# The high part of u read by TensorE in place, as the leading 16 bits of each fp32 word, instead of from a tile that ScalarE casts

## The chip, the cores and the metric

The kernel runs on one core of one Trainium2 chip. The metric is the device time of one launch in microseconds (us); each time named here is a median of runs or belongs to the one profiled execution, and the text says which. The engines are TensorE (PE; its weight loads are listed apart as PEld), VectorE (DVE), ScalarE (ACT), GpSimd (POOL) and SyncE (SP), which issues the DMAs.

## The reference

The input is 8 sequences of 2048 tokens with 256 channels, fp32. Two sublayers follow each other, each with a residual and a layer norm.

```
x = layernorm(x + attn(x))          # token shift, K V R projections, a decayed recurrence, a gate, Wo
x = layernorm(x + ffn(x))
ffn: h = layernorm(x) * g1 + b1n
     u = gelu(h @ ternary(w1).T + b1)          # 256 -> 1024
     out = (layernorm(u) * g2 + b2n) @ ternary(w2).T + b2    # 1024 -> 256
```

Only the second matmul of the feed-forward part is touched. Its left operand is u, the output of the gelu.

## The kernel before

The 16384 tokens are cut into 32 tiles of 512 tokens (four per sequence). Each engine runs its own list of steps, and step i works on several tiles at once: the recurrence of tile i, the output projection of tile i-1, the up projection and gelu of tile i-2, the down projection of tile i-3 and the last layer norm of tile i-4. The first steps, the steps 5 to 28 (a hardware loop over sequences) and the last steps are the same functions; in the first and last ones those that have no tile are left out. Steps 32 to 34 thus have no recurrence: they only drain tiles 29, 30 and 31. The order of the work is written out by hand for each engine, and semaphores are the only link between engines.

TensorE does in a step, in this order: the K, V and R projections (`kvr`, L284), half of the down projection (`down`, L355 to L359), the transposes of the normed rows `hn` (`turn_h`, L294), the other half of `down`, the output projection (`att`, L305), and the up projection in three parts (`up`, L337 and L339), with two small sums of squares between them (`square_rows` L315, `sums` L324).

The up projection writes eight banks' worth of values in turn into three PSUM banks; ScalarE takes each through the gelu (`gelus`, L481) into the fp32 tile `u`, 128 partitions x 8 x 512. For the down projection u is split in two 16-bit parts: `u_hi` is bf16, cast from u by ScalarE in two instructions of 128x2048 (`high_u`, L507), and `u_lo` is fp16, the difference u - u_hi, made by VectorE in two instructions (`low_u`, L680). `down` then loads 128x128 pieces of u_hi and u_lo as weights: for each of 4 groups of tokens and 8 chunks, u_hi with w2_hi, u_hi with w2_lo and u_lo with w2_hi, so 96 loads and 96 matmuls a tile, 64 of the loads from u_hi.

ScalarE's list of a step ends with: gelus 0 to 2, the copy of the square rows (L468), gelus 3 and 4, `high_u` of the first half, gelu 5, `copy_sums` (L474, which writes `sq_tok`), gelus 6 and 7, `high_u` of the second half. VectorE's list of a step has `low_u` of the first half as its last entry; `low_u` of the second half comes early in the next step, behind the first scan of the recurrence. GpSimd's list of a step has `rs_ln2` (L878 to L891), which begins with the wait for `sq_tok`, then `rs_ln1` (L853 to L859) and `norm_h` (L867), which makes `hn` for the transposes of the next step.

Because u_hi is a tile of its own, the gelus of a tile overwrite u as soon as both `low_u` of the tile before are done (L478).

Of the kernel before, what the change touches and what calls it, by code (L numbers as in the profile page):

```python
# [34 lines left out]
BF16 = mybir.dt.bfloat16  # L35
F16 = mybir.dt.float16
ALU = mybir.AluOpType
ACT = mybir.ActivationFunctionType
AX = mybir.AxisListType

P = 128
TOK = 512
Q = TOK // P
# [8 lines left out]
def build(nc, x_in, x_by_channel, Wk, Wv, Wr, Wo, time_decay, time_first, mix_k, mix_v, mix_r,  # L52
# [4 lines left out]
    FC = F // P  # L57
# [8 lines left out]
    with ExitStack() as ctx:  # L66
        def sb(name, shape, dtype=F32):
            return ctx.enter_context(nc.sbuf_tensor(name, shape, dtype))
# [4 lines left out]
        def sem(name):  # L73
            return ctx.enter_context(nc.semaphore(name))
# [41 lines left out]
        hT_hi = sb("hT_hi", [P, KC, TOK], BF16)  # L116
        hT_lo = sb("hT_lo", [P, KC, TOK], F16)
        u = sb("u", [P, FC, TOK])
        u_hi = sb("u_hi", [P, FC, TOK], BF16)
        u_lo = sb("u_lo", [P, FC, TOK], F16)  # L120
        usq = sb("usq", [P, FC, TOK])
        sqrow = sb("sqrow", [P, TOK])
# [42 lines left out]
        mv1_done = sem("mv1_done"); rs1_step = sem("rs1_step"); rs1_done = sem("rs1_done"); shift1_done = sem("shift1_done")  # L165
        x1_done = sem("x1_done"); hn_done = sem("hn_done")
        ht_ready = sem("ht_ready")
        up_ready = sem("up_ready"); u_done = sem("u_done"); usq_done = sem("usq_done"); hi_done = sem("hi_done"); lo_done = sem("lo_done")
        w2_hi_done = sem("w2_hi_done"); w2_done = sem("w2_done")
        down_ready = sem("down_ready"); proj_done = sem("proj_done")  # L170
        rs2_step = sem("rs2_step"); rs2_done = sem("rs2_done")
# [6 lines left out]
        flat_u, flat_usq = (a[:].rearrange("p c t -> p (c t)") for a in (u, usq))  # L178
        w1_raw, w1_pos = flat_u[:, 0:FC * H], flat_u[:, FC * H:2 * FC * H]
        w2_raw, w2_pos = flat_usq[:, 0:FC * H], flat_usq[:, FC * H:2 * FC * H]  # L180
        w2_tern = x1c[:, 1:3].rearrange("p j q h -> p (j q) h")
        w2_full = w2_raw.rearrange("p (c h) -> p c h", c=FC)
        mean_row = z_tok[:, 0, :]
# [2 lines left out]
        def here(i):  # L186
            return not isinstance(i, int) or 0 <= i < NT

        def later(i):
            return not isinstance(i, int) or i > 0  # L190

        def at(i, n):
            return isinstance(i, int) and i == n
# [237 lines left out]
        def _(act):  # L431
            def values(i, j, h):
                n = KC * i + h
                act.wait_ge(v_ready, n + 1)
                if later(i - 1):
                    act.wait_ge(rwkv_done, i - 1)
                act.activation(vh[:, h, j % 2, 1:TOK + 1], kvr_ps[:, 1, :], ACT.Copy).then_inc(v_done, 1)  # L437
                act.wait_ge(r_ready, n + 1)
                act.activation(tr[:, j % 2, h, :], kvr_ps[:, 2, :], ACT.Tanh, scale=0.5).then_inc(tr_done, 1)

            def clamps(i, h):
                n = KC * i + h
                act.wait_ge(dlt_done, n + 1)
                if later(i):
                    act.wait_ge(rwkv_done, i)
                act.activation(e1[:, h, :], dlt[:, h, :], ACT.Relu).then_inc(relu_done, 1)  # L446
                act.activation(e2[:, h, :], dlt[:, h, :], ACT.Relu, scale=-1.0).then_inc(relu_done, 1)  # L447

            def weights(i):
                act.wait_ge(relu_done, 4 * (i + 1))  # L450
                act.activation(e12[:], e12[:], ACT.Exp, scale=-1.0).then_inc(e_done, 1)  # L451

            def high_h(i):
                if later(i):
                    act.wait_ge(up_ready, FC * i)
                for c in range(KC):
                    act.wait_ge(ht_ready, KC * i + c + 1)
                    act.activation(hT_hi[:, c, :], up_ps[:, c, :], ACT.Copy, scale=g1w[:, 0, c:c + 1]).then_inc(split_hi, 1)  # L458

            def ln_den(i):  # L460
                act.wait_ge(den_done, KC * (i + 1))
                act.activation(hist[:, :, LOGDEN, 1:TOK + 1], hist[:, :, DEN, 1:TOK + 1], ACT.Ln).then_inc(ln_done, 1)

            def copy_rows(i):
                act.wait_ge(sq_ready, i + 1)
                if later(i):
                    act.wait_ge(sums_ready, i)
                act.activation(sqrow[:], kvr_ps[:, SQ_BANK, :], ACT.Copy).then_inc(sq_copied, 1)  # L468
# [6 lines left out]

            def gelus(i, f0, f1):
                if later(i):
                    act.wait_ge(lo_done, 2 * i)  # L478
                for f in range(f0, f1):
                    act.wait_ge(up_ready, FC * i + f + 1)  # L480
                    act.activation(u[:, f, :], up_ps[:, f % UP, :], ACT.Gelu, bias=b1f[:, f:f + 1]).then_inc(u_done, 1)  # L481
# [14 lines left out]
            def copy_down(i, q):  # L496
                if later(i):
                    act.wait_ge(z_done, Q * i)
                act.wait_ge(down_ready, Q * i + q + 1)
                act.activation(proj[:, q, :], row_ps[:, q % 2, 0:H + 1], ACT.Copy).then_inc(proj_done, 1)  # L500

            def high_u(i, part):
                f = slice(part * FC // 2, (part + 1) * FC // 2)
                if later(i):
                    act.wait_ge(down_ready, Q * i)
                act.wait_ge(u_done, FC * i + FC // 2 * (part + 1))
                act.activation(u_hi[:, f, :], u[:, f, :], ACT.Copy).then_inc(hi_done, 1)  # L507

            def squares(i, part):
                f = slice(part * FC // 2, (part + 1) * FC // 2)  # L510
                if later(i):
                    act.wait_ge(sq_ready, i)
                act.wait_ge(u_done, FC * (i + 1))
                act.activation(usq[:, f, :], u[:, f, :], ACT.Square).then_inc(usq_done, 1)  # L514
# [8 lines left out]
            def weight_abs():  # L523
                act.wait_ge(ld_w12, 16 * 2)
                act.activation(w1_pos, w1_raw, ACT.Abs, accum_out=wabs[:, 0:1]).then_inc(w_abs, 1)
                act.activation(w2_pos, w2_raw, ACT.Abs, accum_out=wabs[:, 1:2]).then_inc(w_abs, 1)
                act.wait_ge(ld_ffn, 16 * 7)
                act.activation(wo[:], wo[:], ACT.Copy, scale=0.25).then_inc(wo_done, 1)
# [11 lines left out]
            def step(i, j):  # L540
                if here(i):
                    values(i, j, 0)
                if at(i, 0):
                    weight_abs()
                if here(i):
                    clamps(i, 0)
                    values(i, j, 1)
                    clamps(i, 1)
                    act.preload_act_table_set("natural_log_exp_and_others")
                    weights(i)  # L550
                if here(i - 3):
                    copy_down(i - 3, 0)
                    if at(i, 3):
                        act.wait_ge(w2_done, 1)
                    squares(i - 3, 0)
                    copy_down(i - 3, 1)
                if here(i):
                    ln_den(i)
                    act.preload_act_table_set("gelu_and_others")  # L559
                if here(i - 2):  # L560
                    if at(i, 2):
                        act.wait_ge(ln_cols, 1)
                    high_h(i - 2)
                if here(i - 3):
                    copy_down(i - 3, 2)
                if here(i):
                    persists(i)
                if here(i - 3):
                    copy_down(i - 3, 3)
                if here(i):  # L570
                    gammas(i)
                if here(i - 3):
                    squares(i - 3, 1)
                if here(i - 4):
                    z_end(i - 4)
                if at(i, 1):
                    weight_scales()
                if here(i - 2):
                    if at(i, 2):
                        act.wait_ge(b1_done, 1)  # L580
                    gelus(i - 2, 0, 3)
                if here(i - 3):
                    copy_rows(i - 3)
                if here(i - 2):
                    gelus(i - 2, 3, 5)
                    high_u(i - 2, 0)
                    gelus(i - 2, 5, 6)
                if here(i - 3):
                    copy_sums(i - 3)
                if here(i - 2):  # L590
                    gelus(i - 2, 6, FC)
                    high_u(i - 2, 1)
                if at(i, 2):
                    act.wait_ge(w2_centred, 1)
                    act.activation(w2_hi[:, :, 0:H], w2_full, ACT.Copy).then_inc(w2_hi_done, 1)
# [7 lines left out]
        def _(v):  # L603
# [72 lines left out]

            def low_u(i, part):
                f = slice(part * FC // 2, (part + 1) * FC // 2)
                v.wait_ge(hi_done, 2 * i + part + 1)
                v.tensor_tensor(u_lo[:, f, :], u[:, f, :], u_hi[:, f, :], ALU.subtract).then_inc(lo_done, 1)  # L680

            def residual(i, j):
# [284 lines left out]
```

## Time and profile before

| | |
|---|---|
| median of 3 runs (lowest to highest) | 1264.6 us (1264.19 to 1264.61) |
| the profiled execution | 1262.99 us |
| its span, first to last instruction | 1261.2 us |
| mean granted TensorE clock | 0.971 of 2.4 GHz |
| busy: PE / PEld / DVE / ACT / POOL | 1155.0 / 713.0 / 1076.2 / 983.4 / 522.9 us |

PE is busy for 92% of the span, DVE for 85%, ACT for 78%. Matmuls are pipelined, so their durations overlap; the time from the start of one to the start of the next says what one costs. The span has three parts: the start (weights are prepared and the pipeline fills), a long regular middle with one step after the other, and the drain of the last tiles from about 1162 us on.

### The profile page before, as it was taken

The numbers are of one execution on the slowest core, as the hardware profiler recorded it, in microseconds if no ns is written. First come the engines' busy times: TensorE is split into PE (matmuls) and PEld (weight loads), VectorE is DVE, ScalarE is ACT, GpSimd is POOL, SyncE is SP. The second block draws the span as 40 slices with busy tenths as digits, with TensorE's granted clock in tenths as the row PEclk, the third lists the DMA queues.
The fourth block names the chain that finished last, engine by engine and source line by source line (L and its number), as shares of the span: only waits on it lengthen the run. The fifth ranks groups of instructions, "written<-read, shape, count | busy, mean of one in ns | idle before, by whom it ended". The sixth has DMA issues, their size and how long they took to land.

```text
span 1261.2 us, 19765 instructions
## 1 busy us (share of the span) xinstructions
PE 1155.0 (92%) x6466; PEld 713.0 (57%) x6466; DVE 1076.2 (85%) x1692; ACT 983.4 (78%) x1304; POOL 522.9 (41%) x693
## 2 busy tenths in 40 slices
PE   5456899999999999999999999999999999999774
PEld 2233566655666665555666665556666665566553
DVE  6776899999999999999999999999999999997441
ACT  4454788888988888888888888889888888888553
POOL 2023055543344555533344555433345554333341
PEclk9677999999999999999999999999999999999996
DMA  8001101111111011111111111111110111000000
GB/s 271 0 1 34 34 17 51 51 49 36 51 50 50 18 49 50 50 33 50 50 50 35 32 50 50 37 46 50 50 46 21 50 50 34 17 18 17 18 17 34
DMA packets 47028, 54.11 MB, mean 43 GB/s; under 512 B 3600, under 2 KB 38544, under 8 KB 46992
## 3 DMA queue, kind: packets, MB, share of 16 engines
q1 hardware_dynamic: 46992, 53.66, 13.6%
q8 instruction: 19, 0.31, 0.1%
q14 instruction: 17, 0.14, 0.0%
HBM read 36.88 MB, written 16.78 MB: 43 GB/s over the span
## 4 chain that ended last, share of the span: by engine, by line
PE 53%; ACT 19%; issue 13%; DVE 6%; POOL 3%; ACTq 0%; DVEq 0%; POOLq 0%
PE kvr_ps L284 24%; PE up_ps L337 8%; PE up_ps L339 8%; PE row_ps L305 5%; PE kvr_ps L315 5%; ACT e L451 5%; DVE hist L618 3%; ACT hT_hi L458 3%; ACT L559 3%; ACT hist L485 2%; PE kvr_ps L324 2%; ACT proj L500 1%; ACT e L446 1%; ACT e L447 1%; POOL hn L867 1%
## 5 line engine op out<-in xcount | busy, mean ns | idle before, releaser
L284 PE MATMUL kvr_ps<-mixed,wkvr 128*128 128x512 f32 x768 | 343.6, 604 | 48.9 <-DVE dlt L612 37.1
L355 PE MATMUL row_ps<-w_hi,u_hi 128*128 128x257 f16 x1024 | 282.5, 276 | 12.4 <-DVE u_lo L680 11.6
L878 POOL TENSOR_SCALAR rs<-proj 128x4 f32<-128x4 f32 x32 | 47.7, 1492 | 573.7 <-ACT sq_tok L474 573.7
L359 PE MATMUL row_ps<-w_hi,u_lo 128*128 128x257 f16 x1024 | 280.1, 274 | 0.0
L357 PE MATMUL row_ps<-w_lo,u_hi 128*128 128x256 f16 x1024 | 278.2, 272 | 0.0
L284 PEld LDWEIGHTS kvr_ps<-mixed,wkvr 128*128 128x128 f32 x768 | 145.4, 193 | 231.5 <-issue 179.2
L337 PE MATMUL up_ps<-hT_hi,w_tern 128*128 128x512 bf16 x512 | 195.1, 381 | 0.4 <-ACT u L481 0.4
L339 PE MATMUL up_ps<-hT_lo,w_tern 128*128 128x512 f16 x512 | 194.7, 380 | 0.0
L481 ACT ACTIVATE u<-up_ps,b1f 128x512 f32<-128x512 f32 x256 | 163.5, 686 | 28.7 <-PE up_ps L339 27.7
L680 DVE TENSOR_TENSOR u_lo<-u,u_hi 128x2048 f16<-128x2048 f32 x64 | 146.3, 2286 | 31.5 <-ACT u_hi L507 31.5
L305 PE MATMUL row_ps<-wo,rwkv 128*128 128x256 f32 x512 | 126.4, 391 | 9.6 <-ACT proj L500 9.6
L668 DVE SCALAR_TENSOR_TENSOR mixed<-diff,tcol,xT 128x512 f32<-128x512 f32 x192 | 132.1, 744 | 0.7 <-POOL diff L846 0.6
L507 ACT ACTIVATE u_hi<-u 128x2048 bf16<-128x2048 f32 x64 | 122.0, 1906 | 2.9
L514 ACT ACTIVATE usq<-u 128x2048 f32<-128x2048 f32 x64 | 121.6, 1900 | 0.0
L609 DVE TENSOR_TENSOR_SCAN hist<-td,hist,kvr_ps 128x512 f32<-128x512 f32 x64 | 81.9, 1280 | 44.8 <-PE kvr_ps L284 44.7
L867 POOL TENSOR_SCALAR hn<-x_tok,rs 128x256 f32<-128x256 f32 x128 | 115.3, 912 | 9.0 <-POOL rs L859 9.0
L355 PEld LDWEIGHTS row_ps<-w_hi,u_hi 128*128 128x128 bf16 x1024 | 99.5, 97 | 33.9 <-issue 13.2
L357 PEld LDWEIGHTS row_ps<-w_lo,u_hi 128*128 128x128 bf16 x1024 | 101.4, 99 | 22.2 <-issue 9.6
L305 PEld LDWEIGHTS row_ps<-wo,rwkv 128*128 128x128 f32 x512 | 92.3, 189 | 37.8 <-ACT proj L500 25.2
L359 PEld LDWEIGHTS row_ps<-w_hi,u_lo 128*128 128x128 f16 x1024 | 98.7, 96 | 15.3
L437 ACT ACTIVATE vh<-kvr_ps 128x512 f32<-128x512 f32 x64 | 38.2, 597 | 88.1 <-PE kvr_ps L284 88.1
L618 DVE TENSOR_TENSOR_SCAN hist<-e,hist 128x512 f32<-128x512 f32 x64 | 78.7, 1270 | 30.2 <-ACT e L451 30.2
(114 smaller groups left out, 1962.0 us busy)
## 6 DMA issues: line engine op xcount, KB each, us to landing
x_tok<-in_hidden SPq DMA_DIRECT2D x32, 512.0 KB, 3.3
out<-z_tok SPq DMA_DIRECT2D x32, 512.0 KB, 3.3
xT<-in_hidden_by_channel SPq DMA_DIRECT2D x48, 256.5 KB, 4.2
xT<-in_hidden_by_channel SPq DMA_DIRECT2D x16, 256.0 KB, 3.7
u<-in_L_ffn_w SPq DMA_DIRECT2D x1, 1024.0 KB, 7.7
usq<-in_L_ffn_w SPq DMA_DIRECT2D x1, 1024.0 KB, 10.2
wkvr<-in_L_attn_Wk SPq DMA_DIRECT2D x1, 256.0 KB, 2.7
wkvr<-in_L_attn_Wv SPq DMA_DIRECT2D x1, 256.0 KB, 3.1
```

Of the source, the lines that this page charges most:

```text
L284: m = pe.matmul(kvr_ps[:, w, :], wkvr[:, w, c, h * P:(h + 1) * P], mixed[:, w, c, :], start=(c == 0), stop=(c == KC - 1))
L305: m = pe.matmul(row_ps[:, g, q * H:(q + 1) * H], rwkv[:, c, t], wo[:, c, :], start=(c == 0), stop=(c == KC - 1))
L337: pe.matmul(up_ps[:, f % UP, :], w1_tern[:, c, f * P:(f + 1) * P], hT_hi[:, c, :], start=(c == 0), stop=False)
L339: m = pe.matmul(up_ps[:, f % UP, :], w1_tern[:, c, f * P:(f + 1) * P], hT_lo[:, c, :], start=False, stop=(c == KC - 1))
L355: pe.matmul(row_ps[:, q % 2, 0:H + 1], u_hi[:, f, t], w2_hi[:, f, :], start=(f == 0), stop=False)
L357: pe.matmul(row_ps[:, q % 2, 0:H], u_hi[:, f, t], w2_lo[:, f, :], start=False, stop=False)
L359: m = pe.matmul(row_ps[:, q % 2, 0:H + 1], u_lo[:, f, t], w2_hi[:, f, :], start=False, stop=(f == FC - 1))
L481: act.activation(u[:, f, :], up_ps[:, f % UP, :], ACT.Gelu, bias=b1f[:, f:f + 1]).then_inc(u_done, 1)
L507: act.activation(u_hi[:, f, :], u[:, f, :], ACT.Copy).then_inc(hi_done, 1)
L668: v.scalar_tensor_tensor(out=mixed[:, w, c, :], in0=diff[:, c, :], scalar=tcol[:, 2 + w, c:c + 1], in1=xT[:, j, c, 0:TOK], op0=ALU.mult, o ...
L680: v.tensor_tensor(u_lo[:, f, :], u[:, f, :], u_hi[:, f, :], ALU.subtract).then_inc(lo_done, 1)
L867: m = g.tensor_scalar(hn[:, q, :], x_tok[:, j, q, :], rs1[:, 3, q:q + 1], rs1[:, 5, q:q + 1], ALU.mult, ALU.add)
```

## The change

The tile `u_hi` goes away. In its place stands a view of `u`: each fp32 word is seen as two bf16 halves, and the view takes the second one (the leading 16 bits, so u cut off instead of rounded), with a step of 4 bytes from element to element. `down` loads its weights from this view, and `low_u` subtracts it from u. The two ScalarE casts of a tile and their semaphore are removed. `low_u` waits for the gelus of its half and for the `down` of the tile before; the gelus of a tile now wait for the `down` of the tile before, since that reads u.

```diff
--- before.py
+++ after.py
@@ -116,7 +116,6 @@
         hT_hi = sb("hT_hi", [P, KC, TOK], BF16)
         hT_lo = sb("hT_lo", [P, KC, TOK], F16)
         u = sb("u", [P, FC, TOK])
-        u_hi = sb("u_hi", [P, FC, TOK], BF16)
         u_lo = sb("u_lo", [P, FC, TOK], F16)
         usq = sb("usq", [P, FC, TOK])
         sqrow = sb("sqrow", [P, TOK])
@@ -165,7 +164,7 @@
         mv1_done = sem("mv1_done"); rs1_step = sem("rs1_step"); rs1_done = sem("rs1_done"); shift1_done = sem("shift1_done")
         x1_done = sem("x1_done"); hn_done = sem("hn_done")
         ht_ready = sem("ht_ready")
-        up_ready = sem("up_ready"); u_done = sem("u_done"); usq_done = sem("usq_done"); hi_done = sem("hi_done"); lo_done = sem("lo_done")
+        up_ready = sem("up_ready"); u_done = sem("u_done"); usq_done = sem("usq_done"); lo_done = sem("lo_done")
         w2_hi_done = sem("w2_hi_done"); w2_done = sem("w2_done")
         down_ready = sem("down_ready"); proj_done = sem("proj_done")
         rs2_step = sem("rs2_step"); rs2_done = sem("rs2_done")
@@ -178,6 +177,8 @@
         flat_u, flat_usq = (a[:].rearrange("p c t -> p (c t)") for a in (u, usq))
         w1_raw, w1_pos = flat_u[:, 0:FC * H], flat_u[:, FC * H:2 * FC * H]
         w2_raw, w2_pos = flat_usq[:, 0:FC * H], flat_usq[:, FC * H:2 * FC * H]
+
+        u_hi = u[:].rearrange("p c t -> p (c t)").bitcast(BF16).rearrange("p (c t s) -> p c t s", c=FC, s=2)[:, :, :, 1]
         w2_tern = x1c[:, 1:3].rearrange("p j q h -> p (j q) h")
         w2_full = w2_raw.rearrange("p (c h) -> p c h", c=FC)
         mean_row = z_tok[:, 0, :]
@@ -475,7 +476,7 @@
 
             def gelus(i, f0, f1):
                 if later(i):
-                    act.wait_ge(lo_done, 2 * i)
+                    act.wait_ge(down_ready, Q * i)
                 for f in range(f0, f1):
                     act.wait_ge(up_ready, FC * i + f + 1)
                     act.activation(u[:, f, :], up_ps[:, f % UP, :], ACT.Gelu, bias=b1f[:, f:f + 1]).then_inc(u_done, 1)
@@ -498,13 +499,6 @@
                     act.wait_ge(z_done, Q * i)
                 act.wait_ge(down_ready, Q * i + q + 1)
                 act.activation(proj[:, q, :], row_ps[:, q % 2, 0:H + 1], ACT.Copy).then_inc(proj_done, 1)
-
-            def high_u(i, part):
-                f = slice(part * FC // 2, (part + 1) * FC // 2)
-                if later(i):
-                    act.wait_ge(down_ready, Q * i)
-                act.wait_ge(u_done, FC * i + FC // 2 * (part + 1))
-                act.activation(u_hi[:, f, :], u[:, f, :], ACT.Copy).then_inc(hi_done, 1)
 
             def squares(i, part):
                 f = slice(part * FC // 2, (part + 1) * FC // 2)
@@ -582,14 +576,11 @@
                 if here(i - 3):
                     copy_rows(i - 3)
                 if here(i - 2):
-                    gelus(i - 2, 3, 5)
-                    high_u(i - 2, 0)
-                    gelus(i - 2, 5, 6)
+                    gelus(i - 2, 3, 6)
                 if here(i - 3):
                     copy_sums(i - 3)
                 if here(i - 2):
                     gelus(i - 2, 6, FC)
-                    high_u(i - 2, 1)
                 if at(i, 2):
                     act.wait_ge(w2_centred, 1)
                     act.activation(w2_hi[:, :, 0:H], w2_full, ACT.Copy).then_inc(w2_hi_done, 1)
@@ -676,7 +667,9 @@
 
             def low_u(i, part):
                 f = slice(part * FC // 2, (part + 1) * FC // 2)
-                v.wait_ge(hi_done, 2 * i + part + 1)
+                v.wait_ge(u_done, FC * i + FC // 2 * (part + 1))
+                if later(i):
+                    v.wait_ge(down_ready, Q * i)
                 v.tensor_tensor(u_lo[:, f, :], u[:, f, :], u_hi[:, f, :], ALU.subtract).then_inc(lo_done, 1)
 
             def residual(i, j):
```

## Rows read from the trace of the kernel before

**Rows 1.** Busy time, regular middle, then drain: stretch, length, busy us by engine.
```profile
160.00:1127.00 967.00, 958.66 (x5404) 592.37 (x5403) 892.83 (x1411) 817.38 (x1084) 442.52 (x568) 1.00 0.14 42
1162.00:1262.00 100.00, 64.75 (x459) 44.02 (x456) 36.66 (x76) 48.39 (x69) 34.28 (x62) 0.88 0.06 22
```

**Rows 2.** Waits of PE between 160 and 1150 us: total us, times, longest.
```profile
PE row_ps L305 <- ACT proj L500: 8.3, 27, 0.3
```

**Rows 3.** Waits of VectorE's low part of u, over the whole span.
```profile
DVE u_lo L680 <- ACT u_hi L507: 31.5, 7, 12.9
```

**Rows 4.** Groups by line: count, then busy us, mean ns of one.
```profile
L507 ACT ACTIVATE u_hi<-u 128x2048 bf16<-128x2048 f32 x64 | 122.0, 1906 | 2.9
L481 ACT ACTIVATE u<-up_ps,b1f 128x512 f32<-128x512 f32 x256 | 163.5, 686 | 28.7 <-PE up_ps L339 27.7
...
L680 DVE TENSOR_TENSOR u_lo<-u,u_hi 128x2048 f16<-128x2048 f32 x64 | 146.3, 2286 | 31.5 <-ACT u_hi L507 31.5
L355 PEld LDWEIGHTS row_ps<-w_hi,u_hi 128*128 128x128 bf16 x1024 | 99.5, 97 | 33.9 <-issue 13.2 <-DVE u_lo L680 7.5 <-ACT proj L500 1.1
L324 PEld LDWEIGHTS kvr_ps<-ones,sqrow 128*128 128x128 f32 x256 | 34.3, 196 | 6.9 <-ACT sqrow L468 2.4
L907 POOL TENSOR_TENSOR x1c<-usq 128x2048 f32<-128x2048 f32 x1 | 4.5, 4498 | 7.8 <-DVE usq L730 7.8
```

**Rows 5.** ScalarE in order of time, regular step begins: start, us.
```profile
629.39 0.60 ACT L437 ACTIVATE vh<-kvr_ps 128x512 f32<-128x512 f32 x1 [0.70 <-PE kvr_ps L284]
```

**Rows 6.** ScalarE in order of time, start of the kernel.
```profile
127.27 1.91 ACT L595 ACTIVATE w_hi<-usq 128x2048 f16<-128x2048 f32 x1 [2.85 <-POOL usq L913]
```

**Rows 7.** PE in order of time, two neighbouring matmuls of `down`.
```profile
600.56 0.28 PE L355 MATMUL row_ps<-w_hi,u_hi 128*128 128x257 f16 x1
600.67 0.27 PE L357 MATMUL row_ps<-w_lo,u_hi 128*128 128x256 f16 x1
```

**Rows 8.** PEld in order of time, two fp32 weight loads in one row.
```profile
623.06 0.30 PEld L324 LDWEIGHTS kvr_ps<-ones,sqrow 128*128 128x128 f32 x2
```

**Rows 9.** ScalarE in order of time, end of the gelus of tile 29.
```profile
1159.69 1.90 ACT L507 ACTIVATE u_hi<-u 128x2048 bf16<-128x2048 f32 x1
...
1162.06 0.17 ACT L474 ACTIVATE sq_tok<-kvr_ps 128x4 f32<-128x4 f32 x1
...
1163.48 1.91 ACT L507 ACTIVATE u_hi<-u 128x2048 bf16<-128x2048 f32 x1
```

**Rows 10.** PE in order of time, up of tile 29, transposes of tile 30.
```profile
1159.76 0.95 PE L324 MATMUL kvr_ps<-ones,sqrow 128*128 128x1 f32 x8
...
1162.08 0.38 PE L339 MATMUL up_ps<-hT_lo,w_tern 128*128 128x512 f16 x1
...
1174.17 1.09 PE L294 MATMUL up_ps<-ident,hn 128*128 128x128 f32 x8 [2.25 <-POOL hn L867]
```

**Rows 11.** VectorE in order of time, second low part of tile 29.
```profile
1165.42 2.29 DVE L680 TENSOR_TENSOR u_lo<-u,u_hi 128x2048 f16<-128x2048 f32 x1 [1.51 <-ACT u_hi L507]
```

**Rows 12.** GpSimd in order of time, `rs_ln2` of tiles 28 and 31.
```profile
1162.41 1.56 POOL L878 TENSOR_SCALAR rs<-proj 128x4 f32<-128x4 f32 x1 [19.11 <-ACT sq_tok L474]
...
1166.46 1.39 POOL L891 TENSOR_SCALAR rs<-rs,wmean 128x4 f32<-128x4 f32 x1 [0.22 <-POOL rs L888]
...
1249.36 0.26 POOL L891 TENSOR_SCALAR rs<-rs,wmean 128x4 f32<-128x4 f32 x1 [0.22 <-POOL rs L888]
```

**Rows 13.** PE in order of time, last up and `down` of tile 31.
```profile
1221.57 0.38 PE L339 MATMUL up_ps<-hT_lo,w_tern 128*128 128x512 f16 x1
...
1227.37 0.28 PE L355 MATMUL row_ps<-w_hi,u_hi 128*128 128x257 f16 x1 [2.23 <-DVE u_lo L680]
```

**Rows 14.** VectorE in order of time, second low part of tile 31.
```profile
1225.02 2.29 DVE L680 TENSOR_TENSOR u_lo<-u,u_hi 128x2048 f16<-128x2048 f32 x1 [1.51 <-ACT u_hi L507]
```

**Rows 15.** Busy time and granted clock (after POOL's column) around that point.
```profile
1222.00:1228.00 6.00, 2.11 (x18) 1.67 (x19) 4.21 (x4) 2.90 (x3) 4.78 (x7) 1.00 0.00 0
1228.00:1232.00 4.00, 4.00 (x23) 2.91 (x22) 2.96 (x12) 2.18 (x2) 0.52 (x3) 0.58 0.00 0
```

## The prediction

> **What bounds the kernel now.** I read the busy time by stretches first, then the waits, then the engines in order of time at the start, in one regular step and at the end.
>
> In the regular middle the reader sees TensorE busy for 958.66 of 967.00 us, with ScalarE at 817.38 and VectorE at 892.83 [rows 1]. The list of TensorE's waits in nearly the same stretch has one entry: 8.3 us, 27 times, for the copy of the down projection's rows out of PSUM (L500) ahead of the output projection [rows 2]. So there are 27 steps of 967/27 = 35.8 us, and what TensorE does in one sets its length. ScalarE's casts of u are nowhere in that list. VectorE did wait for the casts, 31.5 us, but in only 7 of its 64 subtractions [rows 3]; in order of time one of the 7 lies at the start and six in the drain. The drain is another regime: in its 100 us TensorE is busy for 64.75 and ScalarE for 48.39 [rows 1]. No engine is full there, so chains of waits decide.
>
> **The change part by part.** Durations are of the profiled execution, 1262.99 us (span 1261.2, and 1.8 around it); the median of the runs is 1264.6, so 1.6 more.
>
> *The casts go, regular middle.* 64 instructions of 1.906 us, 122.0 us of ScalarE in all, two a tile [rows 4]. I cost this at nothing in the middle: the first thing that ScalarE does in a step is to wait for TensorE's projections, 0.70 us in the step shown [rows 5], so 3.8 us less in front of it makes that wait longer and nothing earlier. The copies that TensorE waits for [rows 2] come behind this point in ScalarE's list. If ScalarE did start its step earlier for some reason, the most there is to win is those 8.3 us. VectorE's subtractions stay where they are in its list, behind other work, and didn't wait for the casts there [rows 3].
>
> *The start.* ScalarE goes on from tile 0's casts to the rounding of w2, and waits 2.85 us there for GpSimd [rows 6]. Casts removed ahead of that wait win nothing: 0.
>
> *The new waits.* The gelus wait for the `down` of the tile before; TensorE does that ahead of the up projection which every gelu waits for anyway, so it has passed. Behind the waiting gelu stands the rest of ScalarE's list, but the wait is over when it is reached: 0. VectorE's subtraction waits for the same `down`, and for its four gelus, which come before the cast it waited for; behind it stands the next scan of the recurrence, which TensorE waits for, so a later subtraction would tell, but it is never later than now: 0.
>
> *TensorE's loads from the view.* 64 loads a tile, 2048 in all, read 2-byte elements with a 4-byte step. No row shows a strided weight load. Today a load from u_hi takes 97 ns [rows 4] and matmuls start 0.11 us apart [rows 7], so each load lies beside the matmul before it. Bounds: below, 0, as a faster load wins nothing while the matmuls set the pace. Above, the fp32 loads, the slowest here: 196 ns each [rows 4], which if nothing of it lay beside a neighbour's load would put two matmuls 196 instead of 110 ns apart: 0.086 x 2048 = 176 us. But two such loads follow each other after 0.30 - 0.19 = 0.11 us [rows 8], so even that slow form has been delivered at the matmuls' pace. I take 0, the value nearest to rows 7 and 8.
>
> The Trainium skill ("TensorE: Matmul & The Clock Gate", section "Weight-path perf modes — Fast Weight Load (FWL) and DoubleRow") speaks both ways: it says that the fast load fetches 32 bits at a time, two bf16, of which the view would use one, and that it works on packed or strided weights within a wide range of steps. By the first sentence rival 1 would gain, by the second the sum stays; no run here shows it yet.
>
> *VectorE's subtraction* now reads one strided 16-bit operand. It takes 2286 ns for 2048 elements [rows 4]; no row shows the strided form. Below: not faster, as its fp32 operand and its count stay. Above: the slowest two-operand instruction of that size, on GpSimd, 4498 ns [rows 4], so 2.2 us more. VectorE has (967.00 - 892.83)/27 = 2.75 us free a step [rows 1]; two slow ones would take 4.4, so 1.7 x 32 = 54 us more. I take 0: the same line, same engine, same count.
>
> *The drain*, where the gain is. Tile 29: the second cast starts at 1163.48 and the subtraction behind it at 1165.42 [rows 9, 11]. Without casts the last gelu follows the last up projection, whose record ends at 1162.08 + 0.38 = 1162.46 [rows 10], and takes 0.69 [rows 4]; the subtraction can start at 1163.2, 2.2 us earlier. What ends last next is not the `down` behind it but the transposes of tile 30, for which TensorE waits 2.25 us, on GpSimd's `hn` [rows 10]. GpSimd's chain to it starts with `sq_tok`, copied at 1162.06 because the first cast held ScalarE from 1159.69 [rows 9]; its sums are ready at 1159.76 + 0.95 = 1160.71 [rows 10], so it comes 1.3 us earlier. But two of GpSimd's small instructions there are long: 1.56 and 1.39 us, where the second takes 0.26 with VectorE idle [rows 12], and it ends 0.14 after VectorE's subtraction (1165.42 + 2.29 = 1167.71) [rows 11, 12]. So `hn` goes with the end of that subtraction: 2.2 us earlier. Were it tied to `sq_tok` alone, it would be 1.3.
>
> The Trainium skill ("SBUF — State Buffer", section "Who interferes with whom") says that a VectorE instruction with two SBUF inputs contends with a GpSimd instruction that reads SBUF. By that rule the step gains 2.2, without it 1.3; the 1.39 against 0.26 us of rows 12 agree with it.
>
> Tile 30 repeats the pattern, with the same waits in the same order: 2.2 again. In tile 31 no transposes follow; the second half of `down` starts at 1227.37 on the subtraction that starts at 1225.02 [rows 13, 14]. The last up projection ends at 1221.57 + 0.38 = 1221.95 [rows 13], plus a gelu 0.69: subtraction at 1222.7, 2.3 us earlier. One thing more: with TensorE busy for only 2.11 of 6 us ahead, the granted clock fell to a mean of 0.58 (between 1.2 and 2.4 GHz) for the next 4 us of `down` [rows 15], which cost 0.42 x 4 = 1.7 us. The stretch from the last up projection to that half shrinks from 1227.37 - 1221.95 = 5.4 to 3.1 us, with the first half of `down` in it, so I expect the fall to go: 1.7. It may stay (0), or go elsewhere.
>
> Sum: 2.2 + 2.2 + 2.3 + 1.7 = 8.4 us. Profiled execution 1262.99 - 8.4 = 1254.6; median 1264.6 - 8.4 = 1256.2 us.
>
> **The rivals.** 1, slower: the strided load loses its pace and outlasts the matmul beside it; it decides from the point where one load takes over 110 ns of TensorE's time. For it: TensorE has no slack in the middle [rows 1], and no strided load is in the trace. Against: rows 8. At the upper bound 1256.2 + 176 = 1432 us; any few ns over 110 already count 2048 times (10 ns: 20 us).
> 2, slower: VectorE's subtraction is slow on the strided operand: 1256.2 + 54 = 1310 us. Against: of its three operands one changes, and of that one only the step.
> 3, no change: GpSimd's chain in the drain does not come forward (its blocked instructions only move), so tiles 29 and 30 win nothing and the clock falls anyway: 2.3 us, 1262.3. For it: the chain crosses VectorE's work at three places. Against: each of them waits for ScalarE.
> 4, more: ScalarE's freed time does reach the copies of rows 2: 8.3 more, 1247.9. Against: rows 5.
> That the change doesn't do what it says would show as 64 casts still there; the diff leaves none.
>
> **How the numbers follow.** Forecast 0.71; rival 1 0.10; rival 2 0.04; rival 3 0.12; rival 4 0.03. A measurement of this kernel tells 0.2%, 2.5 us, from no change. The forecast and rival 4 are faster: 0.74; rival 3 is the same: 0.12; rivals 1 and 2 are slower: 0.14. The forecast's own range is 1253 to 1260: without the clock's term 1257.9, with 1.3 instead of 2.2 twice 1259.7, and with the fall of the clock further on also shorter about 1253. Rival 3 takes the range to 1263; outside stay 0.14 above and some 0.04 below.
>
> **What would show it.** Right: loads on L355 and L357 still near 97 ns and matmuls 0.11 us apart; the subtraction still 2.29; the middle's step still 35.8 us, with a longer wait of ScalarE at L437; the span shorter only behind 1160 us, by steps of some 2.2; no fall of the clock in tile 31's `down`. Wrong: a step of another length in the middle (rivals 1, 2, 4), a wait of TensorE on the loads, or transposes of tiles 30 and 31 that come no earlier (rival 3).

## The result and the profile after

The changed kernel takes 1272.7 us (median of 4 runs, 1272.4 to 1274.3) where the kernel before took 1264.4 beside it (4 runs, 1263.3 to 1264.6): a ratio of 1.007, interval 1.0052 to 1.0087. It is 8.3 us slower; the forecast was 8.4 us faster. The profiled executions stand at 1274.28 and 1262.99 us, spans 1272.5 and 1261.2: 11.3 us apart, as one lies 1.6 above its median and the other 1.4 below.

The span falls into four parts by the starts of VectorE's 32 multiplications that write `rwkv`, one a tile (us):

| | to the 1st | 1st to 5th | 5th to 32nd | 32nd to the end |
|---|---|---|---|---|
| before | 45.8 | 145.2 | 964.6 | 105.6 |
| after | 46.8 | 146.0 | 979.0 | 100.8 |
| difference | +1.0 | +0.7 | +14.4 | -4.8 |

The drain gained, as forecast, though less. The regular middle, costed at nothing, lost three times as much. Its steps were 35.77 us before; after, they repeat 36.51, 36.51, 36.57, 35.66. (The first column differs from run to run, 45.8 to 47.2 over all kernels here, and is left aside.)

Busy time by engine over the span of the kernel after, then its middle and drain by the columns of [rows 1]:

```profile
PE 1151.4 (90%) x6403; PEld 716.0 (56%) x6466; DVE 1111.4 (87%) x1692; ACT 878.4 (69%) x1240; POOL 562.1 (44%) x693
```

```profile
160.00:1127.00 967.00, 941.48 (x5274) 586.50 (x5326) 913.05 (x1390) 714.70 (x1006) 481.89 (x566) 1.00 0.14 42
...
1162.00:1273.00 111.00, 80.60 (x546) 54.21 (x550) 48.70 (x98) 54.12 (x84) 33.13 (x62) 0.89 0.07 25
```

ScalarE lost an eighth of its work: 714.70 where [rows 1] had 817.38 us. VectorE, from which nothing was taken and to which nothing was given, got busier, 892.83 to 913.05 us, and TensorE idled 25.5 us of the 967 where it had idled 8.3. The waits of TensorE between 160 and 1150 us name the same wait as [rows 2], now 48 times, beside a single one of 0.2 us:

```profile
PE row_ps L306 <- ACT proj L501: 23.3, 48, 0.8
```

The groups by line of the kernel after, whose busy time and mean answer to [rows 3 to 5], and then four groups of the kernel before that those rows don't have:

```profile
L673 DVE TENSOR_TENSOR u_lo<-u 128x2048 f16<-128x2048 f32 x64 | 146.0, 2282 | 23.8 <-ACT u L482 23.8
...
L358 PEld LDWEIGHTS row_ps<-w_lo,u 128*128 128x128 bf16 x1024 | 101.7, 99 | 22.5 <-issue 9.6
L356 PEld LDWEIGHTS row_ps<-w_hi,u 128*128 128x128 bf16 x1024 | 100.0, 98 | 26.9 <-issue 7.5 <-DVE u_lo L673 5.9 <-ACT proj L501 1.1
L697 DVE SCALAR_TENSOR_TENSOR x1c<-x_tok,rs,const_row 128x256 f32<-128x256 f32 x128 | 86.6, 734 | 2.3 <-POOL rs L850 2.3
...
L707 DVE SCALAR_TENSOR_TENSOR z_tok<-proj,rs,x1c 128x256 f32<-128x256 f32 x128 | 69.8, 603 | 17.6 <-POOL rs L884 17.6
...
L438 ACT ACTIVATE vh<-kvr_ps 128x512 f32<-128x512 f32 x64 | 38.2, 597 | 148.9 <-PE kvr_ps L285 148.9
```

```profile
L357 PEld LDWEIGHTS row_ps<-w_lo,u_hi 128*128 128x128 bf16 x1024 | 101.4, 99 | 22.2 <-issue 9.6
...
L704 DVE SCALAR_TENSOR_TENSOR x1c<-x_tok,rs,const_row 128x256 f32<-128x256 f32 x128 | 62.2, 544 | 2.3 <-POOL rs L857 2.3
...
L714 DVE SCALAR_TENSOR_TENSOR z_tok<-proj,rs,x1c 128x256 f32<-128x256 f32 x128 | 56.7, 505 | 19.5 <-POOL rs L891 19.5
...
L437 ACT ACTIVATE vh<-kvr_ps 128x512 f32<-128x512 f32 x64 | 38.2, 597 | 88.1 <-PE kvr_ps L284 88.1
```

The strided loads, with `w2_hi` and with `w2_lo`, take 98 and 99 ns; packed, the same two took 97 [rows 4] and 99. The subtraction takes 2282 ns (2286). ScalarE waits longer for TensorE's projections, 148.9 us in all (88.1). So far the forecast holds. What grew are two instructions of VectorE that the change doesn't touch: `x1c`, 544 ns before and 734 after, and, by half as much, `z_tok` just ahead of it, 505 and 603.

**Why x1c is slow.** In order of time, VectorE's `x1c` (four, one row) and next scan, and GpSimd's `diff`, in one step of the kernel before and then of the kernel after:

```profile
600.71 1.96 DVE L704 SCALAR_TENSOR_TENSOR x1c<-x_tok,rs,const_row 128x256 f32<-128x256 f32 x4
603.07 1.89 POOL L846 TENSOR_TENSOR diff<-xT 128x1024 f32<-128x1024 f32 x1
605.32 2.46 DVE L618 TENSOR_TENSOR_SCAN hist<-e,hist 128x512 f32<-128x512 f32 x2 [0.80 <-ACT e L451]
```

```profile
608.18 3.58 DVE L697 SCALAR_TENSOR_TENSOR x1c<-x_tok,rs,const_row 128x256 f32<-128x256 f32 x4
609.43 2.05 POOL L839 TENSOR_TENSOR diff<-xT 128x1024 f32<-128x1024 f32 x1
609.66 2.11 DVE L697 SCALAR_TENSOR_TENSOR x1c<-x_tok,rs,const_row 128x256 f32<-128x256 f32 x1
613.54 2.43 DVE L609 TENSOR_TENSOR_SCAN hist<-e,hist 128x512 f32<-128x512 f32 x2
```

Before, `diff` starts when the four are over (600.71 + 1.96 = 602.67), and VectorE then idles 0.80 us ahead of its scan: that is its slack. After, `diff` starts 0.23 us ahead of the last `x1c`, and that one ends (611.77) just behind `diff` (611.48): 2.11 us, where the group's mean was 0.54 before. The four take 1.62 us more, the slack of 0.80 is spent, and 0.8 is left over; the step grew by 0.74. The Trainium skill ("SBUF — State Buffer", section "Who interferes with whom") says that a VectorE instruction with two SBUF inputs contends with a GpSimd instruction that reads SBUF, and that the one issued first keeps the other out. The trace agrees: 0.23 us of lead cost 1.6.

The chain of waits of the kernel after carries the delay on, from `x1c` to the copies of `proj` that TensorE waits for (start, us, piece):

```profile
608.18 3.58 DVE x1c L697 x4
...
613.55 2.43 DVE hist L609 x2
...
618.37 1.27 ACT hT_hi L459 x2
619.64 0.28 ACT proj L501
```

**Why diff is early.** `diff` stands in GpSimd's list behind `rs_ln2`, `rs_ln1` and `hn`, a chain that starts with ScalarE's copy `sq_tok`. ScalarE's copy, then the first, the fifth and the last instruction of `rs_ln2`; before, then after:

```profile
625.35 0.17 ACT L474 ACTIVATE sq_tok<-kvr_ps 128x4 f32<-128x4 f32 x1
625.71 1.56 POOL L878 TENSOR_SCALAR rs<-proj 128x4 f32<-128x4 f32 x1 [17.93 <-ACT sq_tok L474]
628.17 0.24 POOL L886 TENSOR_SCALAR rs<-rs 128x4 f32<-128x4 f32 x1 [0.20 <-POOL rs L883]
629.75 2.41 POOL L891 TENSOR_SCALAR rs<-rs,wmean 128x4 f32<-128x4 f32 x1 [0.22 <-POOL rs L888]
```

```profile
632.23 0.17 ACT L475 ACTIVATE sq_tok<-kvr_ps 128x4 f32<-128x4 f32 x1
632.59 0.20 POOL L871 TENSOR_SCALAR rs<-proj 128x4 f32<-128x4 f32 x1 [13.98 <-ACT sq_tok L475]
633.70 2.15 POOL L879 TENSOR_SCALAR rs<-rs 128x4 f32<-128x4 f32 x1 [0.19 <-POOL rs L876]
637.18 0.26 POOL L884 TENSOR_SCALAR rs<-rs,wmean 128x4 f32<-128x4 f32 x1 [0.22 <-POOL rs L881]
```

Before, `sq_tok` came 2.29 us after its sums began on TensorE (623.06, [rows 8]), because ScalarE was casting until 624.9; after, 0.98 us (they begin at 631.25). The first cast used to set when GpSimd began. With it gone the chain starts 1.3 us earlier in the step, and other instructions of it meet VectorE's two `u_lo`. In the steps shown, the first and the last of `rs_ln2` waited behind one before; after, its fifth did, and further on the last of `rs_ln1` (1.22 us, 0.20 before). After the change this differs from step to step: ahead of the `diff` at 609.43 it was the fourth of `rs_ln2` and the second of `rs_ln1` (2.21 and 2.11 us). Where in VectorE's list `diff` then falls is a matter of tenths. In one step of four of this same kernel `diff` starts 0.31 us behind the last `x1c`, which then takes its usual 0.61; this is the step of 35.66 us. First VectorE, then GpSimd:

```profile
537.47 0.61 DVE L697 SCALAR_TENSOR_TENSOR x1c<-x_tok,rs,const_row 128x256 f32<-128x256 f32 x1
```

```profile
537.78 2.06 POOL L839 TENSOR_TENSOR diff<-xT 128x1024 f32<-128x1024 f32 x1
```

In another of the four, the one whose `rs_ln2` begins at 632.59 above, it falls on `z_tok` (`diff` starts at 644.00), which has two SBUF operands too.

### The profile page after: what moved, and what is told of

Same layout as the page of the kernel before. It is cut to its first block, busy times and chain, and to the rows that moved or that the text cites. A ratio compares the mean times of both kernels' runs of the same rounds, so it can differ in the third digit from the quotient of the medians.

```text
span 1272.5 us, 19673 instructions
## 1 busy us (share of the span) xinstructions
PE 1151.4 (90%) x6403; PEld 716.0 (56%) x6466; DVE 1111.4 (87%) x1692; ACT 878.4 (69%) x1240; POOL 562.1 (44%) x693
## 4 chain that ended last, share of the span: by engine, by line
PE 43%; DVE 22%; ACT 13%; issue 12%; POOL 3%; ACTq 0%; DVEq 0%; POOLq 0%
PE kvr_ps L285 16%; PE up_ps L340 7%; PE up_ps L338 6%; DVE x1c L697 4%; DVE hist L609 4%; PE row_ps L306 4%; PE kvr_ps L316 4%; ACT hT_hi L459 3%; ACT L553 3%; DVE hist L600 2%; ACT hist L486 2%; DVE bn L713 2%; PE kvr_ps L325 2%; DVE z_tok L707 2%; ACT e L452 1%
## 5 line engine op out<-in xcount | busy, mean ns | idle before, releaser
L356 PE MATMUL row_ps<-w_hi,u 128*128 128x257 f16 x1024 | 283.4, 277 | 6.0 <-DVE u_lo L673 5.1
L358 PE MATMUL row_ps<-w_lo,u 128*128 128x256 f16 x1024 | 279.0, 272 | 0.0
L871 POOL TENSOR_SCALAR rs<-proj 128x4 f32<-128x4 f32 x32 | 8.1, 252 | 484.7 <-ACT sq_tok L475 484.7
L338 PE MATMUL up_ps<-hT_hi,w_tern 128*128 128x512 bf16 x449 | 171.1, 381 | 0.4 <-ACT u L482 0.4
L673 DVE TENSOR_TENSOR u_lo<-u 128x2048 f16<-128x2048 f32 x64 | 146.0, 2282 | 23.8 <-ACT u L482 23.8
L438 ACT ACTIVATE vh<-kvr_ps 128x512 f32<-128x512 f32 x64 | 38.2, 597 | 148.9 <-PE kvr_ps L285 148.9
L356 PEld LDWEIGHTS row_ps<-w_hi,u 128*128 128x128 bf16 x1024 | 100.0, 98 | 26.9 <-issue 7.5
L358 PEld LDWEIGHTS row_ps<-w_lo,u 128*128 128x128 bf16 x1024 | 101.7, 99 | 22.5 <-issue 9.6
L860 POOL TENSOR_SCALAR hn<-x_tok,rs 128x256 f32<-128x256 f32 x128 | 103.7, 822 | 9.0 <-POOL rs L852 9.0
L338 PEld LDWEIGHTS up_ps<-hT_hi,w_tern 128*128 128x128 bf16 x512 | 52.6, 103 | 77.2 <-ACT u L482 24.8
L697 DVE SCALAR_TENSOR_TENSOR x1c<-x_tok,rs,const_row 128x256 f32<-128x256 f32 x128 | 86.6, 734 | 2.3 <-POOL rs L850 2.3
```

The costliest lines, as they stand in the source:

```text
L338: pe.matmul(up_ps[:, f % UP, :], w1_tern[:, c, f * P:(f + 1) * P], hT_hi[:, c, :], start=(c == 0), stop=False)
L356: pe.matmul(row_ps[:, q % 2, 0:H + 1], u_hi[:, f, t], w2_hi[:, f, :], start=(f == 0), stop=False)
L358: pe.matmul(row_ps[:, q % 2, 0:H], u_hi[:, f, t], w2_lo[:, f, :], start=False, stop=False)
L697: m = v.scalar_tensor_tensor(out=x1c[:, j, q, :], in0=x_tok[:, j, q, :], scalar=rs1[:, 2, q:q + 1], in1=const_row[:], op0=ALU.mult, op1=AL ...
```

## The experiments

Theory T: GpSimd's chain, started earlier by the casts' absence, puts `diff` onto VectorE's `x1c`. Rival S: the strided reads, or the new waits, make the step longer. The runs with `diff` held, with casts without a reader and with `sq_tok` early or late share 22 runs of the kernel before (median 1265.0 us), the other two share 15 (1264.7). A ratio is taken over all runs and is not quite the quotient of the two medians.

**Hold diff alone.** The changed kernel, with one wait on GpSimd:

```diff
+    if not isinstance(i, int) or i >= 5:
+        g.wait_ge(x1_done, i - 2)
     g.tensor_tensor(diff[:], xT[:, j, :, 1:TOK + 1], xT[:, j, :, 0:TOK], ALU.subtract).then_inc(diff_done, 1)
```

> Changed kernel, but GpSimd's diff waits until VectorE has finished the x1c of the same step; sq_tok and the whole chain in front stay early. T: no x1c of 2.1 us is left, step 35.7 to 35.8 us, about 1258 us. S: 1272 us.

Measured: 1257.3 us (1255.9 to 1259.4, 5 runs), ratio 0.9935 (0.9908 to 0.9962). Its `diff` in the step, its `x1c` group, and its wait for `proj`:

```profile
603.80 1.89 POOL L841 TENSOR_TENSOR diff<-xT 128x1024 f32<-128x1024 f32 x1 [0.82 <-DVE x1c L697]
```

```profile
L697 DVE SCALAR_TENSOR_TENSOR x1c<-x_tok,rs,const_row 128x256 f32<-128x256 f32 x128 | 60.4, 529 | 2.3 <-POOL rs L852 2.3
```

```profile
PE row_ps L306 <- ACT proj L501: 8.3, 27, 0.3
```

Making GpSimd, which is busy for 41% of the span, wait another 0.82 us in the step shown turns 8.3 us lost into 7.7 won. `x1c` is back at 529 ns, TensorE's wait for `proj` is that of [rows 2] to the digit, and three steps of four are 35.66 us. T holds; whatever the strided reads cost is still in this kernel.

**The same wait in the kernel before**, where `diff` comes behind `x1c` of itself.

> The kernel before, casts and u_hi tile as they were, with the one new wait of e2: GpSimd's diff waits for VectorE's x1c. Theory T (the wait only takes away the collision that the change made): diff started behind x1c there already (603.07 against 602.67 us), so no change, 1264 us within 0.3%, and e2's gain belongs to the casts that went. Rival U (the wait is an improvement by itself, whatever the casts do): 1257 us as e2.

Measured: 1264.3 us (1262.7 to 1264.9, 10 runs), ratio 0.9994 (0.9985 to 1.0004). The wait is no gain of its own; in the changed kernel it undoes what the change did to `diff`.

**Casts without a reader.** The changed kernel with both casts a tile at their old places, into a tile that nothing reads (the diff is shortened); TensorE and VectorE still take the high part from `u`:

```diff
+u_cast = sb("u_cast", [P, FC, TOK], BF16)
...
+act.activation(u_cast[:, f, :], u[:, f, :], ACT.Copy)
```

> Changed kernel with ScalarE's two casts a tile put back in their old places, into a tile that nobody reads; TensorE and VectorE still read the view, with the new waits. T: the casts only serve as a delay, GpSimd's chain is back in its old place, 1264 us (1262 to 1266). S: 1272 us or more, since the strided reads and the new waits are all there and work is added.

Measured: 1264.0 us (1263.0 to 1264.8, 10 runs), ratio 0.9984 (0.997 to 0.9999). Groups of this kernel:

```profile
L706 DVE SCALAR_TENSOR_TENSOR x1c<-x_tok,rs,const_row 128x256 f32<-128x256 f32 x128 | 62.1, 543 | 2.3 <-POOL rs L859 2.3
...
L357 PEld LDWEIGHTS row_ps<-w_hi,u 128*128 128x128 bf16 x1024 | 100.4, 98 | 27.9 <-issue 7.5 <-DVE u_lo L682 6.6 <-ACT proj L502 1.1
```

122 us of work that serves nothing make the changed kernel 8.6 us faster (1272.7 to 1264.0), back to the kernel before: step 35.77, `x1c` 543. S falls: the strided reads and the new waits are all here, and cost nothing that the time shows.

**Kernel before, sq_tok early.** The casts and packed reads stay; only the order on ScalarE changes, so that the copy goes ahead of the first cast (the conditions around the lines are left out):

```diff
-gelus(i - 2, 3, 5)
-high_u(i - 2, 0)
-gelus(i - 2, 5, 6)
+gelus(i - 2, 3, 6)
 copy_sums(i - 3)
+high_u(i - 2, 0)
 gelus(i - 2, 6, FC)
```

> The kernel before, with its casts and its own u_hi tile, but ScalarE copies sq_tok ahead of the first cast instead of behind it, so GpSimd's chain starts 1.3 us earlier as in the changed kernel. T: slower than before by 4 to 14 us, 1268 to 1278 us, with x1c near 700 ns. S: no slower, 1264 us, as nothing is read with a step and no wait is new.

Measured: 1275.2 us (1270.0 to 1276.0, 6 runs), ratio 1.0056 (1.0032 to 1.008), three steps of four 36.22 us. Its `z_tok` group, tile 0's first subtraction in the fill, and a first subtraction of the middle:

```profile
L713 DVE SCALAR_TENSOR_TENSOR z_tok<-proj,rs,x1c 128x256 f32<-128x256 f32 x128 | 104.3, 873 | 15.6 <-POOL rs L890 15.6
```

```profile
122.75 7.51 DVE L679 TENSOR_TENSOR u_lo<-u,u_hi 128x2048 f16<-128x2048 f32 x1 [7.35 <-ACT u_hi L507]
...
491.42 2.29 DVE L679 TENSOR_TENSOR u_lo<-u,u_hi 128x2048 f16<-128x2048 f32 x1 [1.07 <-ACT u_hi L507]
```

The slowdown appears with nothing of the change but its order. The place was missed: `diff` came earlier still and fell on `z_tok` (873 ns, 505 before), while `x1c` went to 478. Nor is it a clean test of T: the first cast comes later here, and in each of the 27 steps of the middle VectorE's first subtraction now waits 1.1 us for it (29.8 us in all), where the kernel before has no such wait. How the 0.45 us a step divide between this wait and the collision stays open. In the fill, whose part grew by 4.1 us, tile 0's first subtraction started later beside GpSimd's work and took 7.51 us instead of 2.44, and the clock was at 0.50 from 130.0 to 136.8 us.

**Changed kernel, sq_tok late.** The copy goes behind one more gelu (conditions left out again):

```diff
+gelus(i - 2, 6, 7)
 copy_sums(i - 3)
-gelus(i - 2, 6, FC)
+gelus(i - 2, 7 if here(i - 3) else 6, FC)
```

> Changed kernel, but ScalarE copies sq_tok one gelu later (behind gelu 6), about 1.5 us later in its step, which puts GpSimd's chain near where it stood before the change. Theory T (timing: GpSimd's chain starts 1.3 us earlier since the casts are gone, its 1.9 us diff now lands on VectorE's x1c, and VectorE sets the step): x1c falls from 734 to about 540 ns, a regular step from 36.3 to 35.8 us, 1272.7 - 14 = about 1259 us. Rival S (reading u with a 4-byte step, or the new waits, costs something in every step): 1272 us, steps as in the changed kernel.

Measured: 1268.9 us (1266.2 to 1270.9, 10 runs), ratio 1.0023 (1.0007 to 1.0038). The collision went as T has it (`x1c` 543 ns, waits for `proj` 8.3 us in 27), the time did not: steps of 35.93 and a drain of 104.5 us. TensorE at the turn from the up projection to the next projections, in this kernel and then in the one with `diff` held:

```profile
629.70 0.38 PE L340 MATMUL up_ps<-hT_lo,w_tern 128*128 128x512 f16 x1
630.14 1.55 PE L285 MATMUL kvr_ps<-mixed,wkvr 128*128 128x512 f32 x3
```

```profile
626.24 0.38 PE L340 MATMUL up_ps<-hT_lo,w_tern 128*128 128x512 f16 x1
626.46 2.31 PE L285 MATMUL kvr_ps<-mixed,wkvr 128*128 128x512 f32 x5
```

The projections write the bank that `sq_tok` is copied from and wait for the copy: 0.40 to 0.44 us from start to start here, 0.22 with the early copy. That is 0.2 us a step of the 0.27 between 35.93 and 35.66. In the kernel before this distance is 0.25 to 0.28, so the early copy is a small part (0.03) of the 0.11 us by which most steps of the held kernel are shorter than 35.77; what the rest is stays open. As every fourth step is longer there (35.93 to 36.15), its middle is shorter by 1.4 us in all (963.2 against 964.6), which the forecast didn't have. The late copy also costs in the drain: TensorE waited 4.2 us for `hn` ahead of the transposes of tile 30 and again of tile 31, and the clock was at 0.50 for 6.8 us each time (6.8 and 3.4 in the changed kernel, as shown below). So the early copy is worth having; only its follower on GpSimd must be held.

**Three matmuls that nothing reads**, in the kernel with `diff` held, ahead of the transposes of tiles 30 and 31, where TensorE otherwise waits for `hn`:

```diff
+if at(i, NT) or at(i, NT + 1):
+    pe.wait_ge(tr_done, KC * NT)
+    for n in range(3):
+        pe.matmul(kvr_ps[:, 2, :], wkvr[:, 2, 0, 0:P], mixed[:, 2, 0, :], start=True, stop=True)
 turn_h(i - 2)
```

> e2 with three extra fp32 matmuls (2.6 us of work that nobody reads) ahead of the transposes in steps 32 and 33, in the gap in which TensorE waits for GpSimd's hn. Theory C (the drain gave less than forecast since the granted clock fell to 1.2 GHz for one or two stretches behind that gap): no stretch at 0.5 between the end of the middle and tile 31's down, 1.7 to 3.4 us less than e2, 1254 to 1256 us. Rival D (the clock's fall is not behind it, or falls elsewhere): no gain, 1257 us or slightly more.

Measured: 1253.3 us (1252.3 to 1254.3, 5 runs), ratio 0.9908 (0.9895 to 0.9922): the fastest kernel of the study, ahead of both. The medians put it 4.0 us ahead of the one without the matmuls (the two intervals overlap from 0.9908 to 0.9922); the profiled drains are 96.7 and 99.7 us. In the profiled execution of this kernel the granted clock stays at 1.00 to the end of the last `down`:

```profile
1150.00:1186.00 36.00, 32.90 (x206) 21.31 (x204) 23.35 (x47) 21.33 (x33) 12.67 (x20) 1.00 0.06 21
1186.00:1239.00 53.00, 44.93 (x331) 29.44 (x330) 19.52 (x38) 26.73 (x42) 17.13 (x34) 1.00 0.08 27
```

## Why the prediction was wrong

**The step that failed** is the first, the casts in the regular middle: "3.8 us less in front of it makes that wait longer and nothing earlier". The wait did grow. But `sq_tok` stands in front of it too, behind the first cast, and came 1.3 us earlier. The working says this of the drain ("GpSimd's chain to it starts with `sq_tok`", held by the first cast) and names the contention there [rows 9, 12]; ScalarE's list is the same in every step, and the middle has 27 of them. I asked only whether TensorE's wait could shorten, not what GpSimd would meet if it ran earlier. A bound on the slow side was missing: VectorE's slack is 2.75 us a step as a sum, but only the 0.80 us in front of the scan behind `x1c` counted, and one collision costs 1.62.

**Strided loads, subtraction, new waits: right**, at nothing, by the run with casts that nothing reads. Rivals 1 and 2 fall. They held all of the chance of slower: the sign came out theirs, the mechanism was no rival at all. Rival 4 falls too: the waits of [rows 2] grew. Rival 3's mechanism, blocked instructions that only move, did not decide the sign but took most of tile 29's share, as the drain shows.

**The drain: right in kind, 4.8 of 8.4 us.** TensorE's marks in the kernel before that go with [rows 10, 13], then in the kernel after:

```profile
1150.79 1.99 PE L305 MATMUL row_ps<-wo,rwkv 128*128 128x256 f32 x8 [0.25 <-ACT proj L500]
...
1205.39 1.09 PE L294 MATMUL up_ps<-ident,hn 128*128 128x128 f32 x8 [2.24 <-POOL hn L867]
```

```profile
1166.87 1.99 PE L306 MATMUL row_ps<-wo,rwkv 128*128 128x256 f32 x8 [0.25 <-ACT proj L501]
...
1189.61 1.97 PE L295 MATMUL up_ps<-ident,hn 128*128 128x128 f32 x8 [3.80 <-POOL hn L860]
...
1221.11 1.09 PE L295 MATMUL up_ps<-ident,hn 128*128 128x128 f32 x8 [2.24 <-POOL hn L860]
...
1242.43 0.29 PE L356 MATMUL row_ps<-w_hi,u 128*128 128x257 f16 x1 [1.78 <-DVE u_lo L673]
```

From mark to mark, the last being the end of the span (us; "held" has the wait on `diff`, "warm" the unread matmuls too):

| stretch, to | before | after | held | warm | forecast change |
|---|---|---|---|---|---|
| transposes of tile 30 | 23.38 | 22.74 | 22.71 | 22.73 | -2.2 |
| transposes of tile 31 | 31.22 | 31.50 | 29.00 | 29.19 | -2.2 |
| second half of tile 31's `down` | 21.98 | 21.32 | 21.25 | 19.61 | -2.3 |
| end | 33.83 | 30.07 | 31.60 | 30.01 | -1.7 |
| sum | 110.41 | 105.63 | 104.56 | 101.54 | -8.4 |

Tile 29 gave 0.64 of its 2.2. The second `u_lo` did come 2.2 us earlier, but the instruction of GpSimd that it held was another: not the last of `rs_ln2`, as in [rows 12], but the fifth, with 1.6 us of chain still behind it (1181.69 to 1183.29).

```profile
1179.47 2.22 POOL L879 TENSOR_SCALAR rs<-rs 128x4 f32<-128x4 f32 x1 [0.19 <-POOL rs L876]
...
1183.03 0.26 POOL L884 TENSOR_SCALAR rs<-rs,wmean 128x4 f32<-128x4 f32 x1 [0.21 <-POOL rs L881]
```

TensorE, done earlier and not called earlier, then waited 3.80 us for `hn` instead of 2.25, and in that wait its clock went to the lower level. The length of the wait does not settle this: with `diff` held, TensorE waited 3.79 us at the same place and the clock stayed at 1.00, and it fell to 0.50 (from 1202.5 to 1206.0) at the wait of 2.22 us ahead of tile 31's transposes. The stretch behind the transposes of tile 30, and one behind those of tile 31, by the columns of [rows 15]:

```profile
1188.00:1194.00 6.00, 4.39 (x21) 3.56 (x22) 3.40 (x11) 1.37 (x2) 3.15 (x7) 0.50 0.01 3
1222.00:1226.00 4.00, 4.00 (x23) 2.92 (x22) 1.41 (x2) 1.13 (x2) 1.41 (x3) 0.57 0.00 2
```

In finer slices the clock is at 0.50 (1.2 instead of 2.4 GHz) from 1187.9 to 1194.7, of which TensorE worked 5.1 us from 1189.61 on and lost 2.5, and then for 3.4 us, which cost 1.7: 4.2 us in two stretches that the forecast had at full clock. Without them tile 30 would have given 31.22 - (31.50 - 2.5) = 2.2 and tile 31 2.4, which is what they give where the clock did not fall (held, and warm). The fall of [rows 15] went, 1.7 us, and the sums of the last tile ran at full clock as well, so the end gave 3.8. With the matmuls that keep the clock up the drain is 8.9 us shorter: the forecast's 8.4, though with 1.6 less from tile 29 and 2.1 more from the end.

With `diff` held the kernel is 7.7 us below the kernel before where 8.4 was forecast, partly by luck. The profiled executions are 5.7 us apart: the drain gave 5.9, 2.6 less than forecast, and the shorter middle 1.4 that the forecast didn't have, while start and fill took 1.6. The other 2.0 us are no work of the change: the profiled execution of the kernel before lies 2.0 below the median of its 22 runs.

## What to carry to other kernels

When work is taken from an engine, follow everything behind it in its list, up to that engine's next wait, to the other engines that start on it, in every stage and not only where the gain is. Where one of those is GpSimd, see which VectorE instructions with two SBUF operands it will now run beside, and set the price (here about the length of the GpSimd instruction) against the slack ahead of VectorE's next wait, not against its idle time as a sum. If a good order of two engines came about only by timing, one semaphore wait on the engine that has time to spare makes it firm.

## What the hardware showed

- A GpSimd subtraction of 128x1024 fp32, started 0.23 us ahead, made one VectorE instruction of 128x256 take 2.11 us, about as long as the subtraction itself (2.05); started 0.31 us behind, it left it at 0.61.
- Weights of 16 bits read with a 4-byte step load in 98 and 99 ns (97 and 99 with `diff` held), packed ones in 97 and 99, and the step does not show in the time. The Trainium skill ("TensorE: Matmul & The Clock Gate", section "Weight-path perf modes — Fast Weight Load (FWL) and DoubleRow") says both that the fast load fetches two bf16 at a time and that it takes packed or strided weights; by the first, half the fetch would be wasted. These rows agree with the second: the time of a load is the same.
- VectorE's subtraction with one such operand takes 2282 ns against 2286.
- With three matmuls that nothing reads put into each of two waits of 3.79 and 2.22 us, the granted clock stayed at 1.00 (2.4 GHz) behind both, where it had been at 0.50 for 3.4 us behind the second; the kernel's median was 4.0 us lower.
